# A fused LayerNorm, linear attention and gated feed-forward kernel: column sums and the scale of A moved in the engines' orders, rounding without the bit mask, and the K weight loaded in four blocks

## The chip, the cores and the metric

The kernel runs on one core of a Trainium2 chip. The time is the device time of one execution in microseconds (us). A core has five engines with instruction streams of their own: TensorE (PE), VectorE (DVE), ScalarE (ACT), GpSimd (POOL) and SyncE (SP, which here only issues DMA transfers). They meet at semaphores, which this program sets by hand; no scheduler reorders anything.

## The reference

Two batches of 1024 tokens, 512 features (2048 tokens in all), everything float32:

```
xn  = layernorm(x)
Q, K, V = split(xn @ W_in.T + b_in);  Q, K = rope(Q), rope(K)      # first 256 features
A   = sum over tokens of (K / |K|) * V                               # per batch, 512 numbers
s   = (A * Q) @ W_out.T + b_out + xn
g   = silu( ((silu(xn @ q8(Wg) * sg) * (xn @ q8(Wu) * su)) @ q8(Wd)) * sd )
out = x + s * g
```

`q8` rounds a weight to the fp8 type e4m3 and back. Gate and up weights are 512 x 1536, the down weight is 1536 x 512.

## The kernel before, in words

Tokens go in 16 tiles of 128, in four chunks `j` of four tiles. Products keep precision by splitting an operand into two 16-bit parts: `xn_hl` holds a normalised tile as high and low part, PE transposes it (`turn`), ACT copies it out (`xt_hi`, `xt_lo`), and the weights `wi`, `wo` have `_hi` and `_lo` parts. A K or V product of a tile is 12 matmuls of 512 columns, so a tile costs 24.

**Scales.** Before a weight can be split it is scaled by a power of two from its norm. ACT and DVE square its blocks (`sum_squares`), DVE adds (`add_squares`), PE adds over the partitions with a matmul against ones (`sum_partitions`, into the bank `sums`), DVE makes the scale (`piece_scale`, `ffn_scale`), ACT writes the high part (`weight_high`) and DVE the low part (`weight_low`). All sums share one bank, in the order of the list `SUMS`.

**Rounding.** A gate, up or down weight block (128x512) is rounded to fp8 precision by adding and subtracting a large number of the element's own binade. ACT multiplies by 2^20 into bf16 (`scale_up`, L578); DVE clears the sign and the mantissa and sets half a bit (L859, 16-bit integers); two DVE instructions then take the maximum with a floor and add the weight (L867) or subtract it (L875). There are 36 blocks, done in pairs by `quantise`; `ROUND_KV`, `ROUND_GU` and `ROUND_Q` say how many at which step. Six magic tiles are in flight.

**Order.** Chunk 0 starts with the K and V products of all eight tiles of the first batch (`kv_tile`, `kv_first`). DVE takes K out of the ring of four PSUM banks `ring_b` with `take_k` (L884), POOL rotates it (`rotate_k`, L439 to L444), waits for ACT's sum of squares (`square_k`, L601) to make the norm (`norm_k`, L449 and L451), DVE multiplies by V (`times_v`, L901) and POOL adds to `kv_sum` (L462). Then come 12 blocks `i` of gate and up (`gate_up`), where ring A has two banks and ring B four. In chunk 0 block 4 needs the second set of rounded weights, and block 8 the third. `fuse_block` (L941) needs `ffn_scale` of its set. After it, `queries` (four products), the column sum of `kv_sum` into ring A (`sum_tokens`), `down` (three cuts of four blocks over four tiles), and `output`. `scale_a` makes a power-of-two scale for A * Q; `y_high` and `y_low` split that product.

PE carries its instructions in program order, so a sum that it must do holds back everything behind it: the sum of the second gate and up set stands behind block 2 (`SUMS_AT`), that of the third behind block 6, that of the Q weight behind block 7, that of A (`a0`) behind `down`.

The transfers stand in one queue on SP, also in order: four x tiles, the K, V and first gate pieces of 1 MB, small tables and rows, four more x tiles (each waits until a tile of `x_in` is free), rotation tables, then the other pieces, each waiting until the piece three before it is converted.

## Time and profile before

| | us |
|---|---|
| median of 3 runs | 491.47 (491.09 to 491.49) |
| the profiled execution, device time | 490.96 |
| its span, first to last instruction | 489.4 |
| PE busy | 435.3 (89%) |
| DVE busy | 271.6 (56%) |
| ACT busy | 198.6 (41%) |
| POOL busy | 201.7 (41%) |
| mean granted PE clock | 0.978 of full |

PE has the largest share. Busy and idle time do not lie evenly: the first 175 us (chunk 0, with all weight preparation) hold most of the time in which PE stands still, and DVE and POOL are nearly full there. From then on PE runs almost without a gap.

### The profile page before, as it was taken

Reading aid. Unit: us, or ns where it says so; the run is one execution under the profiler, and the core shown is the slowest. Engines: PE = TensorE matmul, PEld = TensorE weight load, DVE = VectorE, ACT = ScalarE, POOL = GpSimd, SP = SyncE. Lnnn points to the kernel's source line nnn. Section 1 sums busy time; section 2 is a strip of 40 time slices with the busy share of each in tenths; the row PEclk is TensorE's granted clock in tenths of the full one; section 3 lists DMA queues with packets and bytes.
Section 4 is the critical chain, followed back from the end, with each engine's and each line's share of the span. In section 5 each row is a group of like instructions: output and inputs, shape, how many; then the busy total and the mean of one; then the engine's idle time right before and its main releaser. Section 6 shows DMA issues by size and latency. Waiting matters only on the chain.

```text
span 489.4 us, 5846 instructions
## 1 busy us (share of the span) xinstructions
PE 435.3 (89%) x2076; PEld 201.7 (41%) x2084; DVE 271.6 (56%) x476; ACT 198.6 (41%) x380; POOL 201.7 (41%) x272
## 2 busy tenths in 40 slices
PE   0599985295999879999999999999999999999996
...
DMA packets 15389, 29.75 MB, mean 61 GB/s; under 512 B 1536, under 2 KB 1536, under 8 KB 15360
## 3 DMA queue, kind: packets, MB, share of 16 engines
q1 hardware_dynamic: 15360, 29.38, 18.1%
...
q14 instruction: 13, 0.11, 0.1%
...
## 4 chain that ended last, share of the span: by engine, by line
PE 72%; DVE 2%; ACT 1%; issue 1%; ACTq 0%; DVEq 0%
PE ring_b L1143 30%; PE ring_a L1143 23%; PE ring_b L1199 9%; PE ring_b L1198 8%; PE turn L1118 1%; DVE kv_or_y L1012 1%; ACT fu_hi L615 1%; ACT xt_lo L557 0%; ACT xt_hi L556 0%; PE ring_a L1210 0%; PE sums L1138 0%; DVE gate_work L941 0%; DVE yy L1023 0%; ACT kv_or_y L667 0%; DVE yy L1027 0%
## 5 line engine op out<-in xcount | busy, mean ns | idle before, releaser
L609 ACT ACTIVATE gate_work<-ring_a,ngs 128x512 f32<-128x512 f32 x48 | 32.9, 686 | 108.7 <-PE ring_a L1143 108.7
L1143 PE MATMUL ring_a<-xt_hi,wg 128*128 128x512 f16 x192 | 74.7, 389 | 1.0 <-ACT gate_work L609 1.0
L1143 PE MATMUL ring_a<-xt_lo,wg 128*128 128x512 f16 x192 | 74.5, 388 | 0.0
L1199 PE MATMUL ring_b<-wd,fu_lo 128*128 128x512 bf16 x192 | 72.8, 379 | 0.5
L1143 PE MATMUL ring_b<-xt_hi,wu 128*128 128x512 f16 x192 | 72.8, 379 | 0.0
L1143 PE MATMUL ring_b<-xt_lo,wu 128*128 128x512 f16 x192 | 72.8, 379 | 0.0
L1198 PE MATMUL ring_b<-wd,fu_hi 128*128 128x512 bf16 x184 | 69.7, 379 | 0.0
L947 DVE TENSOR_TENSOR fu_lo<-gate_work,fu_hi 128x512 f16<-128x512 f32 x36 | 24.9, 692 | 68.1 <-ACT fu_hi L615 68.1
L1143 PE MATMUL ring_b<-wi_hi,xt_hi 128*128 128x512 f16 x128 | 49.0, 383 | 1.2 <-DVE kv_or_y L893 1.2
L1143 PE MATMUL ring_b<-wi_lo,xt_hi 128*128 128x512 f16 x128 | 49.0, 383 | 0.0
L1143 PE MATMUL ring_b<-wi_hi,xt_lo 128*128 128x512 f16 x128 | 49.0, 383 | 0.0
L1143 PE MATMUL ring_b<-wo_hi,kv_or_y 128*128 128x512 f16 x128 | 39.7, 387 | 5.6 <-DVE raw L979 5.6
L941 DVE SCALAR_TENSOR_TENSOR gate_work<-ring_b,nus,gate_work 128x512 f32<-128x512 f32 x48 | 35.7, 744 | 11.3 <-PE ring_b L1143 10.9
L615 ACT ACTIVATE fu_hi<-gate_work 128x512 f16<-128x512 f32 x48 | 29.8, 621 | 14.0 <-DVE gate_work L941 14.0
L601 ACT ACTIVATE kv_or_y<-kv_or_y 128x512 f32<-128x512 f32 x16 | 10.1, 630 | 61.3 <-DVE kv_or_y L884 61.3
L508 POOL TENSOR_TENSOR raw<-raw,bo_row 128x512 f32<-128x512 f32 x16 | 20.3, 1298 | 35.4 <-ACT raw L642 35.4
L493 POOL TENSOR_TENSOR gate_work<-x_in,cosf 128x512 f32<-128x512 f32 x4 | 6.5, 1623 | 68.4 <-ACT x_in L651 68.4
L519 POOL TENSOR_TENSOR fu_lo<-gate_work,fu_hi 128x512 f16<-128x512 f32 x12 | 15.5, 1290 | 39.6 <-ACT fu_hi L615 39.6
L867 DVE SCALAR_TENSOR_TENSOR msum<-yy,raw 128x512 f32<-128x512 bf16 x36 | 30.1, 876 | 0.0
L1143 PEld LDWEIGHTS ring_a<-xt_hi,wg 128*128 128x128 f16 x192 | 19.6, 102 | 23.7 <-issue 1.7
L513 POOL TENSOR_TENSOR yy<-yy,raw 128x512 f32<-128x512 f32 x12 | 15.2, 1263 | 32.7 <-DVE yy L1027 32.7
L1118 PE MATMUL turn<-ident,xn_hl 128*128 128x128 f16 x128 | 11.4, 241 | 19.4 <-ACT xt_lo L557 10.8
(129 smaller groups left out, 780.8 us busy)
## 6 DMA issues: line engine op xcount, KB each, us to landing
...
```

Of the source, the lines that this page charges most:

```text
L508: pool.tensor_tensor(xb[:, t % TPC, :], xb[:, t % TPC, :], bo_row[:, :], ALU.add).then_inc(xb_ready, 1)
L513: pool.tensor_tensor(yy[:, t % 3, :], yy[:, t % 3, :], xf[:, t % TPC, :], ALU.add).then_inc(out_ready, 1)
L519: pool.tensor_tensor(fu_lo[:, i, :], fuse[:, n % 2, :], fu_hi[:, i, :], ALU.subtract)\
L609: nc.scalar.activation(silu_g[:, n % 2, :], ring_a[at_a("gate", j, i) % NA][:, :], ACT.Silu, scale=ngs[:, i:i + 1]).then_inc(silu_ready, 1)
L615: nc.scalar.activation(fu_hi[:, i, :], fuse[:, n % 2, :], ACT.Copy).then_inc(fu_hi_ready, 1)
L867: summed[n] = done(dve.scalar_tensor_tensor(msum[:, n % 2, :], magic[:, n % NMAGIC, :], MAGIC_MIN, raw_of(key)[:, n % KC, :], ALU.max, ALU ...
L941: dve.scalar_tensor_tensor(fuse[:, n % 2, :], ring_b[b % NB][:, :], nus[:, i:i + 1], silu_g[:, n % 2, :], ALU.mult, ALU.mult).then_inc(fus ...
L947: dve.tensor_tensor(fu_lo[:, i, :], fuse[:, n % 2, :], fu_hi[:, i, :], ALU.subtract)\
L1118: last = pe.transpose(turn[:, h, k, :], xn_hl[:, t % 2, h, k * P:(k + 1) * P], ident[:, :])
L1143: last = pe.matmul(dst, lhs, rhs, start=start and n == 0, stop=stop and n == len(terms) - 1)
L1198: pe.matmul(dst[:, :], fu_hi[:, i, c:c + P], wd[:, i, :], start=(i == 0), stop=False)
L1199: last = pe.matmul(dst[:, :], fu_lo[:, i, c:c + P], wd[:, i, :], start=False, stop=(i == IB - 1))
```

## The change

Five edits. None alters a matmul of the main products.

1. **Start.** Two x tiles, then the K weight in four 256 KB transfers with a semaphore each, then V, the other two x tiles, the K and V bias rows and the token tables; the first gate piece comes behind x tile 4. PE does K of tile 0, K of tile 1, V of tile 0, V of tile 1, with the transposes of tiles 2 and 3 and the sum of the V weight in between. POOL makes the low part of tiles 2 and 3. `take_k(0)` and `take_k(1)` stand together.
2. **Rounding.** The mask instruction is gone: ACT takes the absolute value times 2^20, and its bf16 result is used as it is.
3. **Sums.** The sums of sets 2 and 3 and of the Q weight stand one block later on PE. `ffn_scale(0)` stands ahead of `take_v` of the last tile.
4. **A.** The column sum goes to the bank `sums` behind block 9 in chunk 0, DVE takes it there, the sum `a0` stands behind the second query product, and `scale_a(0)` behind the first rounding step of the query stage.
5. **Order around it.** `y_high` and `y_low` of chunk 0 lie between rounding and the output weight's scale, and `scale_down` is spread otherwise.

```
-RING_B = [KV_TILES[0] + KV_TILES[1] + UP_BLOCKS + RING_B_REST,
+RING_B = [KV_START + KV_TILES[1] + UP_BLOCKS + RING_B_REST,
-        SUMS = ["k", "v", "scales", "f0", "f1", "f2", "q", "o", "a0", "a1"]
+        SUMS = ["k", "v", "scales", "f0", "f1", "f2", "q", "t0", "a0", "o", "t1", "a1"]
-        LOW_BY_VECTOR = range(2 * TPC)
+        LOW_BY_VECTOR = [0, 1] + list(range(TPC, 2 * TPC))
-        SUMS_AT = {2: "f1", 6: "f2", 7: "q"}
+        SUMS_AT = {3: "f1", 7: "f2", 8: "q"}
 # SP
-            for t in range(4):
-                load_x(t)
-            load_piece(0)
+            load_x(0)
+            load_x(1)
+            for k in range(KC):
+                sp.dma_start(raw[:, 0, k, :], raw_source(PIECES[0])[:, k, :]).then_inc(k_landed[k], 16)
             load_piece(1)
+            load_x(2)
+            load_x(3)
+            load_rows(((bk_row, b_k), (bv_row, b_v)), kv_rows_landed)
+            sp.dma_start(cost[:, :, :], cos_t).then_inc(table_t_landed, 16)
+            sp.dma_start(sint[:, :, :], sin_t).then_inc(table_t_landed, 16)
+            load_x(TPC)
             load_piece(2)
...
+            for t in range(TPC + 1, 2 * TPC):
                 load_x(t)
+            load_rows(((ds_row, down_s), (bo_row, b_out)), out_rows_landed)
 # POOL
-            for step in range(TPC + 1):
-                norm_step(0, step)
+            rsqrt_var(0)
+            rsqrt_var(1)
+            rsqrt_var(2)
+            xn_low(2)
+            rsqrt_var(3)
+            xn_low(3)
+            for t in range(TPC):
+                shift_of(t)
 # ACT
-                    nc.scalar.activation(magic[:, n % NMAGIC, :], raw_of(key)[:, k, :], ACT.Copy, scale=MAGIC_UP)\
+                    nc.scalar.activation(magic[:, n % NMAGIC, :], raw_of(key)[:, k, :], ACT.Abs, scale=MAGIC_UP)\
 # DVE, quantise
-                    for n in blocks:
-                        m = magic[:, n % NMAGIC, :].bitcast(U16)
-                        dve.wait_ge(scaled_up, n + 1)
-                        made[n] = done(dve.tensor_scalar(m, m, EXPONENT_16, HALF_BIT_16, ALU.bitwise_and,
-                                                         ALU.bitwise_or))
 # DVE, kv_first
+                    if t == TPB - 1:
+                        ffn_scale(0)
                     take_v(t)
 # DVE, chunk 0
                 if j == 0:
-                    for m in range(KC):
+                    quantise(*round_range(TPB + IB))
+                    scale_a(0)
+                    for m in range(1, KC):
                         quantise(*round_range(TPB + IB + m))
+                    y_low(0, 0, 2)
                     add_squares("o")
+                    y_low(0, 2, 4)
                     piece_scale("o")
                     weight_low(("o", 0))
-                if j % 2 == 0:
-                    scale_a(j // 2)
 # PE
+                    if j == 0 and i == 9:
+                        sum_tokens(0)
...
+                    if j == 0 and m == 1:
+                        sum_partitions("a0")
...
-                down(j)
-                if j == 0:
-                    sum_partitions("a0")
+                down(j)
```

ACT at the start, from the squares of the K weight (`wi_hi,ssq`) on, before and then after (`xn_hl` is the high part of an x tile, `xt` the copy out of a transpose, `wi_hi<-raw,scl` the high part of a weight):

```order
L564 ACTIVATE wi_hi,ssq<-raw 128x512 [waits raw_landed0]
L564 ACTIVATE wi_hi,ssq<-raw 128x512
L556 ACTIVATE xt_hi<-turn 128x4x128 [waits turned]
L557 ACTIVATE xt_lo<-turn 128x4x128
L551 ACTIVATE xn_hl<-x_in 128x512 [waits turned,xn_ready]
L556 ACTIVATE xt_hi<-turn 128x4x128 [waits turned]
L557 ACTIVATE xt_lo<-turn 128x4x128
L551 ACTIVATE xn_hl<-x_in 128x512 [waits turned,xn_ready]
L564 ACTIVATE wi_hi,ssq<-raw 128x512 [waits raw_landed1]
L564 ACTIVATE wi_hi,ssq<-raw 128x512
L587 ACTIVATE wi_hi<-raw,scl 128x512 [waits squares_ready,scale_ready]
```

```order
L576 ACTIVATE xt_hi<-turn 128x4x128 [waits turned]
L577 ACTIVATE xt_lo<-turn 128x4x128
L607 ACTIVATE wi_hi<-raw,scl 128x512 [waits squares_ready,scale_ready]
L607 ACTIVATE wi_hi<-raw,scl 128x512 x3
L571 ACTIVATE xn_hl<-x_in 128x512 [waits turned,xn_ready]
L584 ACTIVATE wi_hi,ssq<-raw 128x512 [waits raw_landed1] x2
L576 ACTIVATE xt_hi<-turn 128x4x128 [waits turned]
L577 ACTIVATE xt_lo<-turn 128x4x128
L607 ACTIVATE wi_hi<-raw,scl 128x512 [waits squares_ready,scale_ready]
L607 ACTIVATE wi_hi<-raw,scl 128x512 x3
L571 ACTIVATE xn_hl<-x_in 128x512 [waits turned,xn_ready]
```

The high part of the K weight now stands ahead of the high part of x tile 2, and that of the V weight ahead of x tile 3.

DVE at the end of the K and V stage, from the last `take_k` (`kv_or_y<-ring_b,inv,bk_row`) to the first fuse of block 0 (`gate_work`), before and then after:

```order
L884 SCALAR_TENSOR_TENSOR kv_or_y<-ring_b,inv,bk_row 128x512 [waits kv_added,b_full]
L859 TENSOR_SCALAR yy<-yy 128x512 [waits scaled_up] x2
L867 SCALAR_TENSOR_TENSOR msum<-yy,raw 128x512 [waits rounded,dve_done,raw_landed1] x2
L875 SCALAR_TENSOR_TENSOR wg<-yy,msum 128x512 [waits dve_done,squares_ready] x2
L901 SCALAR_TENSOR_TENSOR kv_or_y<-kv_or_y,krn 128x512 [waits v_ready,k_rotated,krn_ready]
L893 SCALAR_TENSOR_TENSOR kv_or_y<-ring_b,inv,bv_row 128x512 [waits kv_ready,b_full]
L901 SCALAR_TENSOR_TENSOR kv_or_y<-kv_or_y,krn 128x512 [waits v_ready,k_rotated,krn_ready]
L779 TENSOR_SCALAR rnorm<-sums 128x2 [waits sum_full]
L834 SCALAR_TENSOR_TENSOR scl<-rnorm 128x1 [waits sum_taken]
```

```order
L899 SCALAR_TENSOR_TENSOR kv_or_y<-ring_b,inv,bk_row 128x512 [waits kv_added,b_full]
L882 SCALAR_TENSOR_TENSOR msum<-yy,raw 128x512 [waits rounded,scaled_up,raw_landed1] x2
L890 SCALAR_TENSOR_TENSOR wg<-yy,msum 128x512 [waits dve_done,squares_ready] x2
L916 SCALAR_TENSOR_TENSOR kv_or_y<-kv_or_y,krn 128x512 [waits v_ready,k_rotated,krn_ready]
L799 TENSOR_SCALAR rnorm<-sums 128x2 [waits sum_full]
L854 SCALAR_TENSOR_TENSOR scl<-rnorm 128x1 [waits sum_taken]
```

The mask pair is gone, and the scale of set 1 begins ahead of the last V (L893 before, L908 now) and the last `times_v`.

DVE around the scale of A: before it stands behind the low part of the output weight (`wo_lo`), and now inside the query stage, between two roundings of the down weight (`wd`):

```order
L802 SCALAR_TENSOR_TENSOR wo_lo<-raw,scl,wo_hi 128x512 [waits w_hi_ready] x3
L987 TENSOR_REDUCE mx<-asum 128x1 [waits asum_ready]
L988 TENSOR_TENSOR mx<-mx 128x1 [waits dve_done]
L779 TENSOR_SCALAR mr<-sums 128x1 [waits sum_full]
L784 TENSOR_SCALAR mr<-mr 128x1 [waits sum_taken]
```

```order
L890 SCALAR_TENSOR_TENSOR wd<-yy,msum 128x512 [waits dve_done] x2
L799 TENSOR_SCALAR mr<-sums 128x1 [waits sum_full]
L804 TENSOR_SCALAR mr<-mr 128x1 [waits sum_taken]
L806 TENSOR_SCALAR mr<-mr 128x1 [waits dve_done]
L1021 TENSOR_SCALAR mr<-mr,qmax 128x1 [waits dve_done]
L1022 TENSOR_SCALAR scl<-mr 128x1 [waits dve_done]
L1023 TENSOR_SCALAR asc<-asum,scl 128x4 [waits dve_done]
L1025 RECIPROCAL inv<-scl 128x1
L882 SCALAR_TENSOR_TENSOR msum<-yy,raw 128x512 [waits scaled_up,rounded,raw_landed1,dve_done]
```

The whole chain for `asc` moved from behind 20 DVE instructions of rounding and splitting to ahead of them.

## Rows read from the trace of the kernel before

**Rows 1.** Windows: length, busy of PE, PEld, DVE, ACT, POOL, granted clock, DMA, GB/s.

```profile
34.00:77.30 43.30, 39.67 (x207) 18.57 (x205) 42.41 (x68) 25.78 (x63) 42.05 (x64) 1.00 0.15 49
81.00:95.30 14.30, 0.03 (x1) 0.03 (x1) 13.20 (x25) 6.11 (x15) 5.70 (x6) 0.66 0.02 6
111.20:116.10 4.90, 0.14 (x1) 0.00 (x0) 4.90 (x10) 3.83 (x10) 1.22 (x1) 1.00 0.00 0
136.90:169.30 32.40, 32.24 (x154) 15.39 (x156) 23.34 (x37) 18.72 (x35) 12.89 (x8) 1.00 0.20 68
169.30:174.90 5.60, 0.01 (x1) 0.04 (x2) 4.78 (x14) 4.32 (x7) 0.91 (x1) 0.94 0.00 0
```

**Rows 2.** Who waited for whom on PE: total us, times, longest.

```profile
PE sums L1138 <- DVE ssqp L774: 20.6, 3, 14.3
PE ring_b L1143 <- DVE raw L979: 5.6, 1, 5.6
```

**Rows 3.** Timeline at the start: start us, duration, engine, line, operation, shapes, count.

```profile
17.36 2.74 DVE L802 SCALAR_TENSOR_TENSOR wi_lo<-raw,scl,wi_hi 128x512 f16<-128x512 f32 x4 [0.53 <-ACT wi_hi L587]
22.52 2.56 ACT L587 ACTIVATE wi_hi<-raw,scl 128x512 f16<-128x512 f32 x4 [0.19 <-DVE inv L794]
27.43 1.13 ACT L578 ACTIVATE yy<-raw 128x512 bf16<-128x512 f32 x2
29.38 0.72 DVE L884 SCALAR_TENSOR_TENSOR kv_or_y<-ring_b,inv,bk_row 128x512 f32<-128x512 f32 x1
...
32.11 0.55 POOL L449 TENSOR_TENSOR krn<-ksq,mhalf 128x1 f32<-128x1 f32 x1
...
33.02 0.28 PE L1138 MATMUL sums<-mx,ones 128*128 128x1 f32 x2
```

**Rows 4.** POOL's line that makes a low part: ns min/median/max.

```profile
L413 POOL TENSOR_TENSOR xn_hl<-x_in,xn_hl x8: 1152/1156/1160, 197.2 to 324.1; 128x512 f16<-128x512 f32 x8
```

**Rows 5.** POOL's timeline from tile 5's first rotation to tile 6's.

```profile
64.83 0.90 POOL L439 TENSOR_TENSOR kcos<-kv_or_y,cost 128x128 f32<-128x128 f32 x1
...
66.94 0.61 POOL L449 TENSOR_TENSOR krn<-ksq,mhalf 128x1 f32<-128x1 f32 x1
...
71.36 0.90 POOL L439 TENSOR_TENSOR kcos<-kv_or_y,cost 128x128 f32<-128x128 f32 x1
```

**Rows 6.** DVE's timeline, K and V stage.

```profile
66.86 0.49 DVE L859 TENSOR_SCALAR yy<-yy 128x512 uint16<-128x512 uint16 x2
67.26 1.29 DVE L867 SCALAR_TENSOR_TENSOR msum<-yy,raw 128x512 f32<-128x512 bf16 x2
...
81.73 1.68 DVE L901 SCALAR_TENSOR_TENSOR kv_or_y<-kv_or_y,krn 128x512 f32<-128x512 f32 x1 [2.38 <-POOL kv_or_y L444]
83.33 0.15 DVE L779 TENSOR_SCALAR rnorm<-sums 128x2 f32<-128x2 f32 x1
```

**Rows 7.** DVE's timeline, gate and up blocks of chunk 0.

```profile
86.20 0.75 DVE L941 SCALAR_TENSOR_TENSOR gate_work<-ring_b,nus,gate_work 128x512 f32<-128x512 f32 x1
...
102.09 1.28 DVE L867 SCALAR_TENSOR_TENSOR msum<-yy,raw 128x512 f32<-128x512 bf16 x2
...
112.57 2.24 DVE L867 SCALAR_TENSOR_TENSOR msum<-yy,raw 128x512 f32<-128x512 bf16 x2
...
135.16 1.64 DVE L802 SCALAR_TENSOR_TENSOR wi_lo<-raw,scl,wi_hi 128x512 f16<-128x512 f32 x2
```

**Rows 8.** Waits between 60 and 130 us.

```profile
DVE gate_work L941 <- PE ring_b L1143: 6.9, 3, 2.5
```

**Rows 9.** DVE's timeline, rounding of a down block pair beside the rotation of Q.

```profile
144.67 3.43 DVE L867 SCALAR_TENSOR_TENSOR msum<-yy,raw 128x512 f32<-128x512 bf16 x2
```

**Rows 10.** PE on the chain that ended last: start us, us, what.

```profile
147.39 0.89 PE ring_a L1210 x8
...
174.89 11.84 PE ring_b L1143 x48
...
474.15 10.37 PE ring_b L1143 x48
```

More of the change, by code:

```diff
@@ L24 @@
 BF16 = mybir.dt.bfloat16
-U16 = mybir.dt.uint16
 U32 = mybir.dt.uint32
@@ L205, in build @@
         raw_landed = [sem(f"raw_landed{n}") for n in range(NRAW)]
+        k_landed = [sem(f"k_landed{n}") for n in range(KC)]
         small_landed = sem("small_landed")
+        kv_rows_landed = sem("kv_rows_landed")
+        out_rows_landed = sem("out_rows_landed")
         table_t_landed = sem("table_t_landed")
@@ L294, in raw_of, with wait_raw @@
             return raw[:, PIECE[key] % NRAW, :, :]
-        def wait_raw(eng, key):
-            eng.wait_ge(raw_landed[PIECE[key] % NRAW], 16 * (PIECE[key] // NRAW + 1))
+        def wait_raw(eng, key, k0=0, k1=KC):
+            n = PIECE[key]
+            if n == 0:
+                for k in range(k0, k1):
+                    eng.wait_ge(k_landed[k], 16)
+            else:
+                eng.wait_ge(raw_landed[n % NRAW], 16 * (n // NRAW + (n % NRAW > 0)))
         def raw_source(key):
@@ L341, in load_piece, with load_rows @@
                 sp.dma_start(raw[:, n % NRAW, :, :], raw_source(PIECES[n])).then_inc(raw_landed[n % NRAW], 16)
+            def load_rows(rows, landed):
+                for row, src in rows:
+                    sp.dma_start(row[:, :], src.rearrange("(a e) -> a e", a=1).broadcast_to([P, D]))\
+                        .then_inc(landed, 16)
             def load_xf(t):
@@ L863, in quantise @@
                         wait_raw(dve, key)
-                        dve.wait_ge(dve_done, made[n])
+                        dve.wait_ge(scaled_up, n + 1)
                         if n >= 2:
@@ L1007, in q_bound, with y_low @@
                 then(dve.reciprocal(qmax[:, 0:1], qmax[:, 1:2]))
-            def y_low(j):
-                for n, m in enumerate((2, 3, 0, 1)):
+            def y_low(j, n0=0, n1=KC):
+                for n in range(n0, n1):
+                    m = (2, 3, 0, 1)[n]
                     dve.wait_ge(y_hi_ready, KC * j + n + 1)
@@ L1054, in _ @@
                     kv_first()
-                    ffn_scale(0)
                 elif j == 2:
@@ L1204, in sum_tokens @@
             def sum_tokens(b):
-                dst = fill_a("asum", 2 * b, 0)
                 pe.wait_ge(kv_added, TPB * (b + 1))
-                pe.wait_ge(consts_ready, 2)
+                pe.wait_ge(sum_taken, SUMS.index(f"t{b}"))
                 for m in range(KC):
-                    last = pe.matmul(dst[:, m:m + 1], kv_sum[:, m * P:(m + 1) * P], ones[:, 0:1], start=True, stop=True)
-                last.then_inc(a_full, 1)
+                    last = pe.matmul(sums[:, m:m + 1], kv_sum[:, m * P:(m + 1) * P], ones[:, 0:1], start=True,
+                                     stop=True)
+                last.then_inc(sum_full, 1)
             def queries(j):
```

153 lines of the change are left out of this document (85 added, 68 removed).

## The prediction

> **What bounds the kernel now.** I read the windows of time first, then PE's waits, then the timelines of the engine that PE waits for. From 175 us on PE is nearly always busy, so only chunk 0 can give much. There PE stands still in three places [rows 1]: 14.3 us from 81.0 (PE 0.03 busy, DVE 13.2), 4.9 us from 111.2 (DVE 4.9 of 4.9) and 5.6 us from 169.3 (DVE 4.8). The first two are sums of squares that DVE delivers late, the third is the output product, which waits for DVE to take the first down tile out of a bank (L979), and that stands on DVE behind the scale of A and the low part of y [rows 2]. In the K and V stage, 34.0 to 77.3 us, DVE is busy 42.4 and POOL 42.1 of 43.3 us, while PE has 3.6 us of slack [rows 1]. So chunk 0 is bounded by DVE, and in the K and V stage by DVE and POOL together.
>
> The sum is made against the profiled execution, 490.96 us (span 489.4 and 1.6 around it); the runs' median is 491.47, half a microsecond more.
>
> **Start: +3.2 us.** The K weight is ready sooner. Ahead of it lie 0.5 MB of x instead of 1 MB; the squares then wait for x tile 1 more than for the weight. I follow the new order with the durations shown: K squares done near 10.3, sum near 12.5 behind the second transpose, scale near 13.8, low part from 14.7 to 17.4 against 17.36 to 20.1 before [rows 3]: 2.7 us earlier. But from there the new order is a serial chain. Tile 2 is normalised behind that low part (17.9), its high part follows on ACT (18.6), its low part on POOL takes 1.16 us [rows 4] (19.9), its transpose ends at 20.6, K of tile 1 at 23.2 (12 matmuls of 10.37 / 48 = 0.216, the full clock [rows 10], are 2.6), and only then comes the V weight's sum. Its scale is ready at 24.6, so ACT writes the high part of V from 24.7 where it did from 22.52 [rows 3]: +2.1. ACT then does tile 3's high part (27.8), POOL its low part (29.1), PE its transpose (29.8), ACT its copy (30.9), the four squares of the first gate block (33.4) and two magic tiles (34.5), which ended at 28.6 before [rows 3]. Behind those stands the square of K of tile 0, to 35.3, and POOL's norm waits for it: 35.35 against 32.11 [rows 3], +3.2. DVE itself reaches the first take of K at 31.4 instead of 29.38 [rows 3], +2.0. POOL decides, because it has no idle time behind that point. The bounds are -0.9 (PE ends V of tile 1 near 32.1 by this walk, and ended it at 33.0, where the next sum stands [rows 3]; it is the bound if PE alone counted) and +4.5 (PE cold for V of tile 0, about 1.2 more). I take +3.2. Costed at nothing: the first gate piece is issued 7 us later, but its squares start at 30.9; the first up piece now sits behind x tile 7, which waits for tile 3's low part, so it goes out near 29.5 and lands some 6 us later, ahead of its squares at 45. Without that cover, each microsecond of lateness would count on ACT. The four POOL `shift` instructions gathered at 29.1 to 31.4 are covered by the wait for the square.
>
> **Mask in the K and V stage: 0.** Six pairs go, each 0.40 us from start to start (66.86 to 67.26) [rows 6]. But POOL has no gap in this stage: from rotation to rotation 64.83 to 71.36, 6.53 us [rows 5], and DVE's `times_v` needs POOL's result. Faster DVE means DVE waits. What could shorten POOL is less disturbance: its power instruction beside a mask takes 0.61 where it takes 0.55 otherwise [rows 3, 5], only 0.06. The value is 0, between -2.4 (6 x 0.40, if DVE sets the pace) and +1.2 (the next DVE pair moves onto POOL's power instruction and costs 0.2 a tile).
>
> The Trainium skill, "SBUF — State Buffer", on the shared port pair, calls the pair an exclusive lock that whichever of DVE (in a two-port mode or with two SBUF inputs) and GpSimd starts first holds for the whole instruction. By that rule the mask, a tensor_scalar in SBUF, could block POOL for its full duration and its removal would give the 2.4 us back; the trace agrees on the two-input instructions (a pair of L867 takes 2.24 beside POOL's work and 1.28 without [rows 7]) but shows 0.06 for the mask, so I weigh it as a rival.
>
> **Gate and up blocks: -10.1 us.** Until the Q weight's low part is written, at 136.8 [rows 7], DVE's work is one row of instructions, and PE follows it. (a) `ffn_scale(0)` goes from behind the last `times_v` (83.33 to 86.20, 2.8 us) into the 2.38 us for which DVE waited for POOL ahead of it [rows 6, 7]; with the last V it ends close to the moment POOL is done, so all 2.8 are gained. (b) Eight mask pairs lie between there and the Q weight: 8 x 0.40 = 3.2. (c) PE may run block 3 before the sum of set 2 and block 7 before that of set 3, so DVE no longer waits for PE three times: 6.9 [rows 8]. PE needs 16 x 0.216 = 3.45 us a block and DVE about 4, so PE stays ahead, and its sum waits cost only a cold start that DVE's work hides. (d) Against it: in blocks 2, 3, 6 and 7 POOL's `fu_lo` ran while DVE waited; with DVE never waiting it collides with a two-input DVE instruction, 2.24 - 1.28 = 0.96 [rows 7] each, some of it already there in block 3: +2.8. Sum: -2.8 - 3.2 - 6.9 + 2.8 = -10.1.
>
> So the queries start at 136.8 + 3.2 - 10.1 = 129.9. PE by itself would be there at about 129 (block 8 from 113, four blocks of 3.45, the token sum 0.9 [rows 10]), so DVE is last.
>
> **Query, down and output: -6.7 us and -1.5 us.** Before, PE worked from 136.9 to 169.3, 32.4 us, and stood 5.6 more [rows 1]. Now the 0.9 us token sum is ahead of the queries, where PE has slack. DVE has the scale of A 7 us after the queries' start: its sum stands behind two products, 5.2. y's parts are made while PE does `down`. What is late next is the rounding of the last down blocks: DVE has 12 two-input instructions of 0.6 us in d1b, d2a, d2b and six POOL rotations, each of which holds one of them by about 1.1 (four L867 and L875 in the old stage took 3.43 a pair instead of 1.28 [rows 9]): 7 + 7.2 + 6.6 = 20.8 us behind the queries' start. ACT scales them to 23.4; PE wants them at 24.3 (10.5 and two cuts of 6.9). Then the output weight: its sum at 24.6, scale 25.5, high and low part to 29.1, and the first down tile is taken at 29.9, ahead of PE at 31.4. So output starts at 129.9 + 31.4 = 161.3, against 174.9 [rows 10]: -13.6, of which 6.9 are the +3.2 - 10.1 above and 6.7 are from here. And it starts without a pause, so the 48 output matmuls take 10.37 instead of 11.84 [rows 10]: -1.5. The cover is thin, 0.9 us at the third cut and 1.5 at the output.
>
> **After chunk 0: 0.** The same orders follow, PE is full, and the move of the second batch's sum sits beside PE work.
>
> Sum: +3.2 + 0 - 10.1 - 6.7 - 1.5 = -15.1, so 475.9, and with half of the difference to the median 476.1.
>
> **Rivals.**
> R1, *the early stage gives too*: the K and V stage runs at DVE's pace, or the chain of tiles 2 and 3 is shorter than walked. For it: DVE is as full as POOL there [rows 1], and the lock above. Against: POOL has no gap. With -2.4 for the masks 473.7, with the start at -0.9 as well 469.6.
> R2, *the thin cover fails*: rounding of d2 under POOL's rotations ends 4 us later, so PE stands at the third cut and at the output. For it: one pair took 3.43 [rows 9]. Against: before, the same work ended well ahead. 476.1 + 4 = 480.1.
> R3, *slower*: PE's clock stays low in the K and V stage. PE would begin in pieces, with pauses before tile 2's transpose and of 2.5 us before V of tile 0, and then be fed tile by tile. At half clock a matmul takes 0.43 instead of 0.216, so a tile of 24 takes 10.3 us where POOL's period is 6.5 [rows 5] and more in the first tiles: PE becomes the bound, about +3.5 a tile for six tiles, and +3.45 for each of the three blocks behind: 31 us, 507. It passes the old time if the clock stays down for more than about four tiles. Against: with 8% slack in that window the granted clock is 1.00 [rows 1].
> R4, *the sums moved do nothing*: DVE still waits for PE three times, because ACT's `silu` comes late instead. 476.1 + 6.9 = 483.
>
> **Numbers.** Forecast 0.60, R1 0.20, R2 0.11, R4 0.06, R3 0.03. Likeliest time 476.1. All but R3 are faster by far more than 0.2%, about 1 us, which is what a measurement of this kernel can tell from no change. The range reaches into R1 and R2: 469.5 to 481.5.
>
> **What would show it.** After: POOL's first `norm_k` near 35.4; rotations still 6.5 us apart, with DVE idle before `times_v`; DVE without idle time from 87 to 130; PE waiting some 8 us at the sum of set 2 and 1 to 2 us at that of set 3; queries near 130; no wait before the output product, near 161. I am wrong if the norm comes by 32, if the distance of rotations falls to 6.1, if DVE still waits for PE in the blocks, or if PE waits at the third cut.

## The result and the profile after

| | before | after |
|---|---|---|
| median | 491.28 us (490.57 to 491.49, 4 runs) | 474.16 us (473.90 to 474.56, 4 runs) |
| ratio | | 0.9655, interval 0.9638 to 0.9671 |
| profiled execution, span | 490.96, 489.4 | 474.38, 472.6 |
| mean granted clock of TensorE | 0.978 | 0.988 |

The change takes 17 us off, 3.5%; 476.1 was forecast, with a range of 469.5 to 481.5. First the windows of the kernel after that answer to [rows 1]; after the length stand the busy times of PE, PEld, DVE, ACT and POOL, the granted clock, the DMA share and GB/s.

```profile
34.00:84.90 50.90, 45.33 (x231) 20.60 (x230) 44.93 (x72) 34.44 (x87) 48.63 (x80) 1.00 0.32 107
84.90:95.00 10.10, 3.94 (x19) 1.88 (x18) 10.04 (x13) 4.90 (x12) 5.71 (x4) 0.89 0.00 0
112.20:116.20 4.00, 3.87 (x19) 1.75 (x19) 3.97 (x9) 2.67 (x7) 2.07 (x1) 1.00 0.71 223
127.80:159.30 31.50, 31.50 (x148) 14.47 (x149) 27.30 (x44) 22.90 (x42) 12.40 (x9) 1.00 0.23 76
159.30:162.00 2.70, 2.70 (x14) 1.24 (x13) 0.69 (x1) 2.70 (x6) 2.70 (x4) 1.00 0.00 0
```

From the queries to the output product PE has no gap, and none at the output's start, where it stood 5.6 us. POOL is busy 48.6 of 50.9 us in the K and V stage, DVE 44.9: POOL bounds that stage now. The waits for sums of squares on PE [rows 2] and of DVE in gate and up [rows 8], in total, times, longest; the second answer is for 84 to 130 us:

```profile
PE sums L1181 <- DVE ssqp L794: 7.7, 3, 6.2
```

```profile
DVE kv_or_y L916 <- POOL kv_or_y L458: 1.0, 1, 1.0
DVE gate_work L963 <- ACT gate_work L629: 0.9, 1, 0.9
```

20.6 us of PE's waits became 7.7, and DVE waits for PE in the blocks no more. The start, the rows that answer to [rows 3]:

```profile
14.72 2.74 DVE L822 SCALAR_TENSOR_TENSOR wi_lo<-raw,scl,wi_hi 128x512 f16<-128x512 f32 x4 [0.87 <-ACT wi_hi L607]
15.62 0.59 PE L1186 MATMUL ring_b<-wi_hi,xt_hi 128*128 128x512 f16 x1 [2.72 <-DVE wi_lo L822]
20.27 0.63 PE L1186 MATMUL ring_b<-wi_hi,xt_lo 128*128 128x512 f16 x1
23.92 0.28 PE L1181 MATMUL sums<-ssqp,ones 128*128 128x1 f32 x2
24.23 0.16 DVE L799 TENSOR_SCALAR rnorm<-sums 128x1 f32<-128x1 f32 x1 [3.35 <-PE sums L1181]
25.19 2.56 ACT L607 ACTIVATE wi_hi<-raw,scl 128x512 f16<-128x512 f32 x4 [2.57 <-DVE inv L814]
31.84 0.60 ACT L576 ACTIVATE xt_hi<-turn 128x512 f16<-128x512 f16 x1 [3.57 <-PE turn L1161]
33.25 1.39 DVE L899 SCALAR_TENSOR_TENSOR kv_or_y<-ring_b,inv,bk_row 128x512 f32<-128x512 f32 x2
36.30 0.62 ACT L621 ACTIVATE kv_or_y<-kv_or_y 128x512 f32<-128x512 f32 x1
37.09 0.55 POOL L463 TENSOR_TENSOR krn<-ksq,mhalf 128x1 f32<-128x1 f32 x1 [0.84 <-ACT kv_or_y L621]
```

The K weight's low part stands at 14.72, as forecast, but the sum of V, 23.92, comes 2.9 us later than before, because two products of K are ahead of it on PE. The twelve matmuls of K of tile 0 (15.62 to 20.69) ran 0.43 us apart, the lower of TensorE's two levels (1.2 GHz; at 2.4 they are 0.216 apart), behind a wait of 2.7 us. V of tile 0 began at 26.92 at the full clock, fell to the lower one after four matmuls and ended at 31.06. POOL in the K and V stage, tiles 3 and 4, against [rows 5]:

```profile
55.34 0.45 POOL L453 TENSOR_TENSOR kcos<-kv_or_y,cost 128x128 f32<-128x128 f32 x1
...
56.99 0.99 POOL L463 TENSOR_TENSOR krn<-ksq,mhalf 128x1 f32<-128x1 f32 x1
...
59.94 1.71 POOL L476 TENSOR_TENSOR kv_sum<-kv_sum,kv_or_y 128x512 f32<-128x512 f32 x1
61.75 0.58 POOL L432 TENSOR_SCALAR shift<-mv,rstd 128x1 f32<-128x1 f32 x1
62.30 0.45 POOL L453 TENSOR_TENSOR kcos<-kv_or_y,cost 128x128 f32<-128x128 f32 x1
```

Then, on DVE and PE, the end of that stage, the two sums in gate and up and the Q weight's last low part [rows 6, 7]:

```profile
84.96 1.68 DVE L916 SCALAR_TENSOR_TENSOR kv_or_y<-kv_or_y,krn 128x512 f32<-128x512 f32 x1 [0.96 <-POOL kv_or_y L458]
94.49 0.59 PE L1181 MATMUL sums<-ssqp,ones 128*128 128x2 f32 x2 [6.16 <-DVE ssqp L794]
112.24 0.38 PE L1181 MATMUL sums<-ssqp,ones 128*128 128x2 f32 x2 [1.05 <-DVE ssqp L794]
126.08 1.64 DVE L822 SCALAR_TENSOR_TENSOR wi_lo<-raw,scl,wi_hi 128x512 f16<-128x512 f32 x2
```

and the chain that ended last [rows 10], start, length, what:

```profile
127.78 5.35 PE ring_a L1186 x24
...
159.51 10.36 PE ring_b L1186 x48
...
457.28 10.37 PE ring_b L1186 x48
```

The 48 output matmuls take 10.36 us instead of 11.84: they begin at the full clock.

To see where the time went I cut every profile at the same six events: POOL's first `norm_k`, the last `times_v`, PE's sums of f1 and f2, the first query matmul, the first output matmul. The table has the lengths between them in us; all are differences of start times in the timelines. E1 to E12 are the kernels of the next section.

| kernel | to norm | to last times_v | to f1 | to f2 | to queries | to output | rest of span | span |
|---|---|---|---|---|---|---|---|---|
| before | 32.1 | 49.6 | 13.5 | 20.9 | 20.7 | 38.0 | 314.5 | 489.4 |
| after | 37.1 | 47.9 | 9.5 | 17.8 | 15.5 | 31.6 | 313.3 | 472.6 |
| E1 old start | 32.0 | 48.3 | 10.5 | 17.3 | 15.5 | 31.5 | 313.1 | 468.4 |
| E2 mask back | 36.6 | 48.8 | 11.3 | 19.6 | 18.0 | 33.2 | 313.2 | 480.8 |
| E3 old sums | 36.9 | 47.8 | 9.5 | 20.3 | 19.7 | 31.6 | 313.1 | 478.8 |
| E4 late A | 36.7 | 47.8 | 10.5 | 17.3 | 15.5 | 37.1 | 315.7 | 480.7 |
| E5 late ffn_scale(0) | 36.1 | 47.7 | 12.7 | 17.3 | 16.5 | 31.6 | 313.2 | 475.2 |
| E6 before, no mask | 31.2 | 48.3 | 12.7 | 20.4 | 21.4 | 38.0 | 315.1 | 487.2 |
| E7 V's sum first | 33.7 | 48.1 | 9.5 | 17.7 | 15.6 | 31.6 | 313.3 | 469.5 |
| E8 squares first | 35.6 | 47.9 | 10.5 | 17.3 | 15.5 | 31.6 | 313.2 | 471.6 |
| E9 = E7 + E8 | 33.1 | 47.9 | 9.5 | 17.8 | 16.5 | 31.6 | 313.2 | 469.6 |
| E10 = E2 + E3 | 37.2 | 48.8 | 11.3 | 21.8 | 21.8 | 33.0 | 313.3 | 487.1 |
| E11 = E1 + f1's sum at 4 | 30.8 | 48.5 | 12.7 | 15.2 | 16.7 | 31.6 | 313.2 | 468.4 |
| E12 = E1 + new loads | 36.4 | 48.5 | 9.5 | 17.7 | 15.6 | 31.6 | 313.3 | 472.5 |

Two things to know when reading it. The first column wanders between profiles of one and the same start: 30.8 to 32.1 for the old one (before, E1, E6, E11), 36.1 to 37.2 for the new one (after, E2 to E5, E10). The third and fourth trade up to 1 us and keep their sum within 0.6 (after, E1, E4, E8); the fifth can be 1 us longer with nothing changed there (E9 against E7 and E8).

From before to after, with the second decimal: +4.98, -1.75, -4.01, -3.12, -5.17, -6.48, -1.25, together -16.80.

The third to fifth columns together are the gate and up stretch, from the last `times_v` to the first query matmul. This is what DVE did in it, in us, read from its timelines: each instruction counts from its start to the start of the next one, less the idle time between them. The last row counts, behind the sums of f1 and f2, the matmuls after which the next began 0.38 to 0.43 us later and not 0.216: those at the lower clock.

| | before | after | E2 | E3 | E5 | E6 | E10 |
|---|---|---|---|---|---|---|---|
| waits | 7.2 | 0.3 | 0.3 | 8.2 | 0.4 | 10.8 | 8.9 |
| masks | 3.2 | 0 | 3.9 | 0 | 0 | 0 | 3.9 |
| the rounding's two-input instructions (`msum`, `wg`, `wu`, `wd`) | 24.2 | 24.5 | 27.0 | 23.1 | 25.3 | 23.2 | 24.2 |
| `ffn_scale` | 6.5 | 4.0 | 4.0 | 4.0 | 6.6 | 6.5 | 3.9 |
| everything else | 14.1 | 14.0 | 13.8 | 14.2 | 14.2 | 14.1 | 14.2 |
| the stretch | 55.1 | 42.8 | 48.9 | 49.5 | 46.6 | 54.6 | 54.9 |
| matmuls at the lower clock | 15 | 11 | 10 | 10 | 9 | 22 | 21 |

### The profile page after: what moved, and what is told of

Read it like the earlier page. It is cut to its first block, busy times and chain, and to the rows that moved or that the text cites. A ratio compares the mean times of both kernels' runs of the same rounds, so it can differ in the third digit from the quotient of the medians.

```text
span 472.6 us, 5836 instructions
## 1 busy us (share of the span) xinstructions
PE 436.2 (92%) x2084; PEld 200.7 (42%) x2084; DVE 261.6 (55%) x440; ACT 197.6 (42%) x378; POOL 201.1 (43%) x274
## 3 DMA queue, kind: packets, MB, share of 16 engines
q1 hardware_dynamic: 15408, 29.38, 18.4%
## 4 chain that ended last, share of the span: by engine, by line
PE 73%; POOL 10%; DVE 6%; issue 5%; ACT 5%; DMA 1%; DVEq 0%; POOLq 0%; ACTq 0%
PE ring_b L1186 32%; PE ring_a L1186 22%; PE ring_b L1242 9%; PE ring_b L1243 9%; POOL kcos L453 2%; POOL kv_sum L476 1%; POOL krn L463 1%; PE turn L1161 1%; POOL ksin L454 1%; POOL kv_or_y L457 1%; DVE msum L882 1%; POOL kv_or_y L458 1%; DVE wi_lo L822 1%; DVE gate_work L963 1%; ACT xt_hi L576 1%
## 5 line engine op out<-in xcount | busy, mean ns | idle before, releaser
L1186 PE MATMUL ring_a<-xt_hi,wg 128*128 128x512 f16 x192 | 73.7, 384 | 1.6 <-ACT gate_work L629 1.6
L1242 PE MATMUL ring_b<-wd,fu_hi 128*128 128x512 bf16 x192 | 72.8, 379 | 0.0
L1186 PE MATMUL ring_b<-wi_hi,xt_hi 128*128 128x512 f16 x128 | 50.0, 390 | 8.0 <-DVE wi_lo L822 5.4
L1186 PE MATMUL ring_b<-wi_hi,xt_lo 128*128 128x512 f16 x128 | 50.3, 393 | 0.0
L1186 PE MATMUL ring_b<-wi_lo,xt_hi 128*128 128x512 f16 x128 | 50.1, 392 | 0.0
L635 ACT ACTIVATE fu_hi<-gate_work 128x512 f16<-128x512 f32 x48 | 29.8, 622 | 11.2 <-DVE gate_work L963 11.2
L621 ACT ACTIVATE kv_or_y<-kv_or_y 128x512 f32<-128x512 f32 x16 | 10.1, 628 | 57.2 <-DVE kv_or_y L899 57.2
L507 POOL TENSOR_TENSOR gate_work<-x_in,cosf 128x512 f32<-128x512 f32 x4 | 5.1, 1269 | 66.7 <-ACT x_in L673 66.7
L522 POOL TENSOR_TENSOR raw<-raw,bo_row 128x512 f32<-128x512 f32 x16 | 20.3, 1306 | 30.3 <-ACT raw L664 30.3
L882 DVE SCALAR_TENSOR_TENSOR msum<-yy,raw 128x512 f32<-128x512 bf16 x36 | 31.2, 905 | 0.1
L427 POOL TENSOR_TENSOR xn_hl<-x_in,xn_hl 128x512 f16<-128x512 f32 x10 | 12.2, 1218 | 39.5 <-ACT xn_hl L571 39.5
L533 POOL TENSOR_TENSOR fu_lo<-gate_work,fu_hi 128x512 f16<-128x512 f32 x12 | 17.4, 1447 | 27.0 <-ACT fu_hi L635 26.9
L1186 PEld LDWEIGHTS ring_b<-xt_hi,wu 128*128 128x128 f16 x192 | 18.9, 98 | 23.1 <-issue 0.8
```

The costliest lines, as they stand in the source:

```text
L427: pool.tensor_tensor(xn_hl[:, t % 2, 1, :], x_in[:, t % TPC, :], xn_hl[:, t % 2, 0, :], ALU.subtract)\
L522: pool.tensor_tensor(xb[:, t % TPC, :], xb[:, t % TPC, :], bo_row[:, :], ALU.add).then_inc(xb_ready, 1)
L533: pool.tensor_tensor(fu_lo[:, i, :], fuse[:, n % 2, :], fu_hi[:, i, :], ALU.subtract)\
L621: nc.scalar.activation(square[:, :], kk[:, t % NK, :], ACT.Square, accum_out=ksq[:, t:t + 1])\
L635: nc.scalar.activation(fu_hi[:, i, :], fuse[:, n % 2, :], ACT.Copy).then_inc(fu_hi_ready, 1)
L882: summed[n] = done(dve.scalar_tensor_tensor(msum[:, n % 2, :], magic[:, n % NMAGIC, :], MAGIC_MIN, raw_of(key)[:, n % KC, :], ALU.max, ALU ...
```

## The experiments

Each kernel was timed in turn with the kernel before on the same chip; the ratio is to that kernel. The medians of the kernel before in these series were 490.24 to 491.56 us, so times from different series compare to about 1 us. E3's four runs spread more than the others, 479.97 to 483.69 us, and its profile is of one of the two shorter ones; E10's seven runs span 486.21 to 489.06.

| | time, us | ratio and interval |
|---|---|---|
| after | 474.16 | 0.9655 (0.9638 to 0.9671) |
| E1 old start | 469.71 | 0.9575 (0.9546 to 0.9603) |
| E2 mask back | 482.50 | 0.9838 (0.9804 to 0.9872) |
| E3 old sums | 481.98 | 0.9825 (0.9781 to 0.9868) |
| E4 late A | 482.25 | 0.9835 (0.9805 to 0.9865) |
| E5 late ffn_scale(0) | 476.93 | 0.9703 (0.9684 to 0.9722) |
| E6 before, no mask | 489.06 | 0.9950 (0.9930 to 0.9970) |
| E7 V's sum first | 471.17 | 0.9589 (0.9568 to 0.9610) |
| E8 squares first | 472.97 | 0.9627 (0.9611 to 0.9643) |
| E9 both | 471.38 | 0.9601 (0.9576 to 0.9625) |
| E10 mask and old sums | 488.60 | 0.9935 (0.9913 to 0.9958) |
| E11 f1's sum behind block 4 | 470.82 | 0.9595 (0.9565 to 0.9626) |
| E12 new loads alone | 474.17 | 0.9650 (0.9627 to 0.9673) |

The first five each undo one part of the change in the kernel after.

**E1, the old start.** Load order, the prologues of ACT, DVE, POOL and PE, and the place of the first K products are as before; in PE's prologue, for one:

```
-            kv_product("k", 0)
             transposes(2)
-            kv_product("k", 1)
+            transposes(3)
             sum_partitions("v")
-            kv_product("v", 0)
-            transposes(3)
-            kv_product("v", 1)
```

> The kernel after with the start alone put back as it was before: five x tiles and the K weight in one transfer first, the low parts of x all on VectorE, both products of K of tiles 0 and 1 behind the first norm, the old order on every engine. My theory: the new start costs what norm_k(0) came late, 32.11 to 37.09 us, so about 5 us at that place, of which the KV stage gave 1.75 us back, so 3.2 us; this kernel should take 3 us less than the kernel after, about 471 us (470 to 472.5). Rival: the new start is worth its trouble, because its K products of tiles 0 and 1 are gone from the KV stage and TensorE has less behind it there: then this kernel is no faster, 474 to 478 us.

(The old start loads four x tiles first, not five as this text has it.) Measured 469.71 us. The first norm of E1, on POOL:

```profile
32.03 0.54 POOL L455 TENSOR_TENSOR krn<-ksq,mhalf 128x1 f32<-128x1 f32 x1
```

32.03 against 37.09 in the kernel after, and of these 5.1 us the K and V stage of the kernel after takes 0.5 back (47.9 for 48.3). The new start is the one part of the change that costs time. The kernel without it beats both: its ratio's interval ends below where that of after begins.

**E2, the mask back** behind every rounding:

```
-  nc.scalar.activation(magic[...], raw_of(key)[:, k, :], ACT.Abs, scale=MAGIC_UP)
+  nc.scalar.activation(magic[...], raw_of(key)[:, k, :], ACT.Copy, scale=MAGIC_UP)
...
+  made[n] = done(dve.tensor_scalar(m, m, 0x7F80, 0x0040, ALU.bitwise_and, ALU.bitwise_or))
```

> The kernel after with the mask instruction put back behind every rounding (ScalarE's Abs is Copy again). My theory: eight pairs of 0.40 us stand ahead of the query blocks on VectorE, and are on its path there, 3.2 us; the KV stage is held by GpSimd and does not feel it (VectorE waits 0.83 us a tile there), so the time is 3 to 4 us above the kernel after, about 477.5 us. Rival, VectorE sets the pace of the KV stage too: 5.6 us or more above, 480 us. Second rival, a mask lies beside ScalarE's own work everywhere: under 1 us, 475 us.

Measured 482.50, 8.3 us above the kernel after and so above every time named; the words "5.6 us or more" of the first rival cover it, but not for its reason, since the K and V stage lost only 0.9. By the stages: +0.9 in K and V, +6.1 from there to the queries, +1.7 to the output. The masks by groups on DVE (line, count, busy us, mean ns of one, idle before), first of E2 from 81 to 137 us, then of E2 from 137 to 175 us:

```profile
L879 DVE TENSOR_SCALAR yy<-yy 128x512 uint16<-128x512 uint16 x17 | 5.7, 373 | 0.0
```

```profile
L879 DVE TENSOR_SCALAR yy<-yy 128x512 uint16<-128x512 uint16 x8 | 4.9, 653 | 0.0
```

and the same two stretches of the kernel before:

```profile
L859 DVE TENSOR_SCALAR yy<-yy 128x512 uint16<-128x512 uint16 x16 | 3.9, 281 | 0.0
```

```profile
L859 DVE TENSOR_SCALAR yy<-yy 128x512 uint16<-128x512 uint16 x8 | 3.1, 432 | 0.0
```

These means mislead if they are taken for the price of a mask. The seventeenth mask of the first line stands behind the first query matmul (136.22, 1.21 us). Of the sixteen ahead of it fifteen took 0.28 us each, as all sixteen did in the kernel before, and one took 0.92 beside POOL's work. From start to start they hold DVE for 3.9 us, not 3.2. Of the rest of the 6.1 us, 2.5 are the other rounding instructions, 27.0 us for 24.5, which stand beside POOL's work at other places once the masks are back. Behind the first query three masks took 1.21 to 1.36 us in E2, and one took 1.36 and one 0.41 in the kernel before, each beside a POOL instruction; the others took 0.28. In `down` PE then waits, where after does not; E2's timeline of PE:

```profile
153.06 0.39 PE L1247 MATMUL ring_b<-wd,fu_hi 128*128 128x512 bf16 x1 [1.14 <-ACT wd L614]
```

That is the second cut of `down`, and at the sum ahead of the third PE waits another 0.27 us. I had called this cover thin: it holds in the kernel after, where PE is busy 31.50 of 31.50 us, and fails here.

**E3, the old sums.**

```
-        SUMS_AT = {3: "f1", 7: "f2", 8: "q"}
+        SUMS_AT = {2: "f1", 6: "f2", 7: "q"}
```

> The kernel after with the sums over partitions of f1, f2 and q behind TensorE's blocks 2, 6 and 7 as before, and not behind 3, 7 and 8. My theory: the two waits of VectorE for TensorE's gate and up blocks come back (6.9 us together before), less the 2.8 us that I charged to shared ports: 4.1 us above the kernel after, 478 us; up to 6 us above if that charge was too large. Rival: the waits only move between the engines, since TensorE now waits 6.16 us at the same sum of f1: no difference, 474 us.

Measured 481.98, 7.8 us above after (the profiled spans differ by 6.2). PE's sum of f1, and DVE's waits between 84 and 134 us:

```profile
94.18 0.59 PE L1181 MATMUL sums<-ssqp,ones 128*128 128x2 f32 x2 [10.21 <-DVE ssqp L794]
```

```profile
DVE gate_work L963 <- PE ring_b L1186: 7.2, 4, 3.0
```

The sum is at the same time as after (94.49), since DVE sets it; but PE stood 10.2 us instead of 6.2 and has block 3 still before it. DVE's idle time grows by 7.9 us in all (8.2 for 0.3), its rounding instructions take 1.4 less (23.1 for 24.5), and the stages lose 6.7. So this term stands, and my deduction of 2.8 us for shared ports was too large: 1.4 of it shows here. The loss of 6.2 us by the spans and 7.8 by the medians is above my theory's 4.1 and at or above its upper bound of 6.

**E4, late A.** The scale of A, the products' rounding and the sum a0 go back behind the output weight and the down product:

```
-        SUMS = [..., "q", "t0", "a0", "o", "t1", "a1"]
+        SUMS = [..., "q", "t0", "o", "a0", "t1", "a1"]
...
-                    scale_a(0)
-                    for m in range(1, KC):
+                    for m in range(KC):
```

> The kernel after with the scale of chunk 0's A and its products' rounding put back behind the output weight on VectorE, ScalarE's y_high in one piece and TensorE's sum a0 behind the down product. My theory: the output product of chunk 0 waits again for the output weight's low part and VectorE's row, 6.3 to 6.7 us, and the blocks that follow the wait begin at the half clock, 1.4 us: about 8 us above the kernel after, 482 us. Rival: VectorE gets the time back in the queries and the rotation, since it now starts 9 us earlier there: 2 us above, 476 us.

Measured 482.25, 8.1 us above. On the chain that ended last, E4's output product:

```profile
164.97 13.21 PE ring_b L1181 x48
```

The 5.6 us of PE's wait are back, my theory's 8 us came out, and behind the wait the 48 matmuls take 13.21 us instead of 10.36, 2.9 us for the low clock, where the kernel before paid 1.5. From 165 to 169 us the granted clock is 0.50:

```profile
165.00:169.00 4.00, 4.00 (x10) 1.40 (x11) 1.61 (x3) 3.11 (x6) 4.00 (x4) 0.50 0.18 66
```

**E5, ffn_scale(0) late:**

```
-                    if t == TPB - 1:
-                        ffn_scale(0)
                     take_v(t)
                 times_v(t)
...
                     kv_first()
+                    ffn_scale(0)
```

> The kernel after with ffn_scale(0) behind the KV stage's last product again, and not in GpSimd's last tile. My theory: VectorE waits for GpSimd's rotation there anyway (81.63 to 83.35 us holds ffn_scale in a wait), so its 1.7 to 2.8 us come back whole: 476 to 477 us. Rival: the 6.16 us for which TensorE waits at f1 are not VectorE's chain but a gap that has slack: under 0.5 us, 474 us.

Measured 476.93, +2.8, as expected. Its stretch to the queries is 3.7 us longer, of which `ffn_scale` itself is 2.6 and the rounding instructions 0.9. PE's sum of f1 moves back by 3.2 us after the stage before it:

```profile
96.62 0.59 PE L1180 MATMUL sums<-ssqp,ones 128*128 128x2 f32 x2 [9.36 <-DVE ssqp L794]
```

**E6, the kernel before without its mask**, the opposite of E2 from the other side:

```
-  nc.scalar.activation(magic[...], raw_of(key)[:, k, :], ACT.Copy, scale=MAGIC_UP)
+  nc.scalar.activation(magic[...], raw_of(key)[:, k, :], ACT.Abs, scale=MAGIC_UP)
```

> The kernel before with the mask instruction taken out and ScalarE's Copy made Abs, nothing else. My theory: in the kernel before VectorE also carries 8 masks ahead of the query blocks, 3.2 us, and in gate and up it waits 6.9 us for TensorE, part of which takes the gain up: 2 to 4 us below before, 488 us. Rival, VectorE sets the pace of the KV stage: 5.6 us below or more, 485.5 us. Second rival, the waits for TensorE take all of it: no difference, 491 us.

Measured 489.06 against 491.39, -2.3 us: the forecast of the first theory, but the same edit is worth 8.3 in the kernel after. The first norm is 0.9 us earlier, which is inside what that column wanders; the K and V stage gives 1.3 and the next two 1.3 together. Then 0.7 is given back before the queries and 0.5 in the rest of the span. Windows of E6 over the sum of f2 and block 7:

```profile
109.00:113.00 4.00, 0.35 (x3) 0.33 (x3) 4.00 (x7) 3.79 (x10) 1.41 (x1) 0.76 0.00 0
113.00:117.00 4.00, 4.00 (x12) 1.52 (x12) 2.74 (x6) 0.60 (x3) 0.00 (x0) 0.50 0.68 262
117.00:121.00 4.00, 3.00 (x14) 1.24 (x13) 1.67 (x7) 0.93 (x2) 1.15 (x1) 0.89 0.00 1
```

and the same of the kernel after:

```profile
109.00:113.00 4.00, 2.95 (x16) 1.30 (x14) 4.00 (x7) 4.00 (x12) 1.42 (x1) 1.00 0.00 0
113.00:117.00 4.00, 3.91 (x20) 1.72 (x19) 3.83 (x12) 2.31 (x4) 2.35 (x2) 1.00 0.81 262
```

A faster DVE meets a PE that stood and then runs at half clock: 12 matmuls in 4 us instead of 20. The kernel before runs at half clock behind this sum too, but for 7 matmuls where E6 does for 11, and over the whole stretch for 15 against 22. DVE waits: 10.8 us in E6 and 7.2 in the kernel before. That is where the 3.2 us of masks went. From the queries to the output nothing moves (38.0 in both); I read it so that A is what is late there, as E4 suggests.

**E7, V's sum first** on PE, and **E8, the squares first** on ACT, both from the kernel after:

```
             transposes(2)
-            kv_product("k", 1)
             sum_partitions("v")
+            kv_product("k", 1)
```

> The kernel after with the sum of the V weight ahead of the product of K with tile 1 on TensorE. My theory: the chain that ends in norm_k(0) runs over TensorE at 21.33 to 23.92 us, where the sum of V stands behind K of tile 1; it should come 2.6 us earlier, VectorE's wait of 3.35 us at 24.23 goes, and with it up to 2.6 us of the end: 471.5 us. Rival: norm_k(0) then waits for ScalarE's squares and the rounding, whose inputs do not move: 474 us.

```
+            square_k(0)
+            xn_high(TPC)
```

(ahead of the first gate block's squares and scaling)

> The kernel after with ScalarE's squares of K's first tile and the high part of x tile 4 ahead of the first gate block's squares and scaling. My theory: norm_k(0) waits for ScalarE (square_k at 36.30 us, behind 3.5 us of the gate block's work), so it starts near 34.5 and up to 2.4 us of the end go: 472 us. Rival: the gate block's rounding comes as much later on VectorE, and VectorE bounds the stage between 85 and 128 us: 474 us or above.

Measured 471.17 and 472.97. E7, the sum of V and the norm:

```profile
21.39 0.34 PE L1181 MATMUL sums<-ssqp,ones 128*128 128x1 f32 x2
...
33.73 0.54 POOL L463 TENSOR_TENSOR krn<-ksq,mhalf 128x1 f32<-128x1 f32 x1
```

The sum is 2.5 us earlier, the norm 3.4, the span 3.1: the chain of the start does run over PE's order. E8 has the norm 1.5 us and the span 1.0 us earlier, half of what was expected. Since the norm wanders by 1.0 us among kernels with one start, and the intervals of E8 and after overlap, this gain is small and barely told from none; nothing behind it is later.

**E9, both:**

> The kernel after with both edits that brought the first norm forward: the V weight's sum ahead of the product of K with tile 1 on TensorE (alone 469.5 us of span) and ScalarE's squares of K's tile 0 and the high part of x tile 4 ahead of the first gate block (alone 471.6). My theory: the two hold the first norm one after the other, so the gains add: norm_k(0) at 32.3 us (33.73 less 1.46), span 468.0, 469.5 us. Rival: with the sum earlier ScalarE is no longer late and its order is worth nothing: 471 us.

Measured 471.38. The norm is at 33.14, 0.6 earlier than in E7, and the span is the same (469.6, 469.5). The rival holds: with the sum early, ACT's order is worth almost nothing. Even so the norm stays 1 us behind E1's.

**E10, mask and old sums together:**

> The kernel after with both put back: the mask behind every rounding and the sums behind blocks 2, 6 and 7. Each alone made the time about 8 us longer (span 480.8 and 478.8 against 472.6). My theory now: VectorE's masks cost their time only while TensorE's blocks keep ahead; with the old sums VectorE waits 11.1 us for them in all, and the masks go into these waits, as in the kernel before, where taking the mask out gave 2.3 us. So the mask adds 2 to 3.5 us to the old sums: 484.5 us. Rival, the two are independent costs: 8.2 more, 490 us.

Measured 488.60. My theory fell. On top of the old sums the mask costs 6.6 us by the medians and 8.3 by the spans, about as much as alone, though DVE waits for PE there. I read it so: each microsecond by which DVE is later moves the sum on which PE stands, and with it DVE's next wait. This reading isn't tested by itself. What the runs show is that the two costs add, within 2 us: together 14.5 us by the spans and 14.4 by the medians, the single ones 14.4 and 16.2.

**E11, the old start and f1's sum behind block 4:**

```
-        SUMS_AT = {3: "f1", 7: "f2", 8: "q"}
+        SUMS_AT = {4: "f1", 7: "f2", 8: "q"}
```

> The kernel after with the old start (alone 469.7 us) and the sum of f1 behind TensorE's block 4 and not 3, f2 and q as in the kernel after. My theory: TensorE still waits 6.96 us at f1 for VectorE's add and can do one more block in that time (8 + 8 matmuls of 0.21 us, 3.5 us), as the move from 2 to 3 turned 10.2 us of wait into 6.2; 2 to 3.5 us off, 466.5 us. Rival: VectorE bounds this stage and its scale of f1 then waits for block 4's end: no gain, 470 us or slower.

Measured 470.82, no better than E1: the theory fell and the rival holds. PE's wait only changes its name; E11, PE's timeline:

```profile
86.86 0.61 PE L1164 MATMUL ring_a<-xt_hi,wg 128*128 128x512 f16 x1 [4.27 <-ACT gate_work L615]
...
91.89 0.28 PE L1159 MATMUL sums<-ssqp,ones 128*128 128x2 f32 x2
...
107.04 0.53 PE L1159 MATMUL sums<-ssqp,ones 128*128 128x2 f32 x2 [4.49 <-DVE ssqp L780]
```

PE can't run block 4 so far ahead: it waits for ACT's silu to empty a bank of ring_a. The wait at f1 is gone, 4.27 us stand before it and 4.49 at f2. From the last `times_v` to the queries E11 takes 44.5 us, E1 43.4.

**E12, the old start with the new loads:**

> The kernel of the first experiment (the old start, all else new, 469.7 us) with the new order of loads alone: x tiles 0 and 1, then the K weight in four blocks, then the V weight, x tiles 2 and 3; every engine keeps the old order. From the sum of K's squares to the first norm the old start takes 18.5 us, the new one 24.7, 21.5 with V's sum ahead. My theory: the loss is TensorE's product of K with tiles 0 and 1 ahead of V's sum, and not the loads, so this kernel stays within 1 us of the first experiment, 469 to 470.5 us. Rival: the loss lies in the loads: VectorE takes the statistics of tiles 2 and 3 ahead of K's squares in the old order and now waits for them behind two weights, 2 to 4 us later, 472 to 474 us.

Measured 474.17, and the rival holds. DVE at E12's start:

```profile
11.71 0.69 DVE L750 BATCH_NORM_STATS2 bn<-x_in 128x6 f32<-128x512 f32 x1 [5.72 <-DMA x_in<-x]
```

x tile 2 stands behind both weights and comes 5.7 us after DVE wants it, so the sum of K is at 17.98 us instead of 13.50. From there to the norm it takes 18.4 us, as in E1 (18.5), E6 (18.5) and before (18.5). So the start has two parts. The new loads need the new orders, which have K's sum at 12.2 to 12.6 us; and the new orders take 23.8 to 24.7 us from there to the norm, 21.5 with V's sum first, 20.6 with the squares first too. Even the best of them, E9, has the norm at 33.1, behind the old start's 30.8 to 32.1. The earlier K's sum is worth little besides: with the old loads it stood at 12.20 in E11 and at 13.57 in the kernel before, and this is all that the first column of the old start wanders.

## Why the prediction was right, term by term

The mechanism was right, and the time came out 1.9 us under the forecast; the terms were less exact than the sum, which two errors that cancel brought closer than it deserved.

- **Start.** Forecast +3.2 at the first norm, within -0.9 and +4.5; measured +5.0, outside. The walk took PE at the full clock. Its upper bound had V of tile 0 at the low clock for about 1.2 us more, and that came true: V of tile 0 took 4.1 us and not 2.6, tile 3's transposes started at 31.06 where the walk had them done at 29.8, and ACT waited 3.57 us for them. What no bound held is that K of tile 0 ran at the low clock as well (5.1 us for 12 matmuls), so V's sum stood at 23.92 and not near 23.2, and that POOL's low parts took 1.48 and 1.45 us instead of 1.16. E7 shows the largest single part of the loss: V's sum behind the second product is worth 3.4 us at the norm. E12 shows why the new loads can't have the old orders, x tile 2 behind two weights. E1 shows the sign: the whole part costs.
- **K and V stage.** Forecast 0; measured -1.7. E2 and E6 put the mask at -0.9 and -1.3 of it, inside the bounds of -2.4 and +1.2; E1 puts 0.5 on the new start, which I read as K of tiles 0 and 1 done ahead. That POOL sets the pace was right. By the lock that the Trainium skill describes ("SBUF — State Buffer", "Who interferes with whom", the shared port pair) the whole 2.4 us could have come back; the runs show 0.9 to 1.3 of it. POOL's period was 6.74 us before and 6.44 after, each the average over the six periods from tile 1's rotation (37.43, 42.49) to tile 7's (77.88, 81.11); the 6.53 of [rows 5] is one period and below that average. These six periods hold the whole gain of the stage; with the mask back the average is 6.68 (E2), and 6.49 in the kernel before without it (E6). Where in the period it lies was not isolated: the stalls moved, `krn` L463 takes 1.0 in most tiles where 0.61 stood in most, and `kv_sum` 1.26 in most where 1.72 stood. This term and the start's error cancel by luck: the last `times_v` came 3.2 us later, just the +3.2 of the sum.
- **Gate and up.** Forecast -10.1; measured -12.3 to the queries. The second table splits it in the forecast's own terms: (a) `ffn_scale(0)` 2.4 (forecast 2.8), (b) masks 3.2 (3.2), (c) DVE's waits 6.9 (6.9). The mis-sized step is (d), "+2.8" for collisions with `fu_lo`: the two-input rounding instructions took 24.5 us after and 24.2 before, so it was 0.3. The collisions were in the kernel before already, at other places.
- **Parts undone one by one do not add.** ffn_scale(0) 3.7, masks 6.1 and sums 6.7 make 16.5, and the stage gave 12.3, while the terms of the order as a whole, above, do add. The difference lies mostly in the table's third row: each undone part also moves the rounding instructions against POOL's work, by +2.5 us in E2, +0.9 in E5 and -1.4 in E3; and in E3 and E2 the waits and the masks are themselves about 1.0 and 0.6 larger than in the kernel before. By the medians the mask alone is worth 2.3 in the kernel before and 8.3 after. E10 shows that mask and sums add, so the old sums are not what hides the mask in the kernel before. There DVE's waits took the gain up (7.2 to 10.8 us in E6); from E10 to E3, the same edit with the start, A and `ffn_scale(0)` of the kernel after, they shrank (8.9 to 8.2), and PE had 11 matmuls fewer at the lower clock, where it had 7 more in E6. Which of the three parts decides this was not isolated.
- **Query, down and output.** Forecast -6.7 and -1.5; measured -6.5 and -1.2. E4 gives 5.6 and 2.5 back.
- **After chunk 0.** Forecast 0. The rest of the span holds the output product's 1.5 us and 0.2 the other way.
- **Rivals.** R1 held in part, for the K and V stage and not for the start. R2 not, though with the mask back PE does wait in `down` (E2). R4 not: DVE has no wait for PE in the blocks, and E3 shows what the moved sums are worth. R3's cause was there, the low clock at the start, and gone by tile 2: the clock is 1.00 over the K and V stage.
